# Gathers by a table of token numbers in place of scatters, and a routing stage in a new order, in a four-layer transformer kernel

## The chip, the core and the metric

The kernel runs on one core of a Trainium2 chip. The metric is the device time of one execution in microseconds (us), lower is better. Five engines run side by side and meet at semaphores: TensorE (PE; its weight loads are listed as PEld), VectorE (DVE), ScalarE (ACT), GpSimd (POOL) and SyncE (SP), whose queue issues most DMAs. POOL issues the indirect DMAs, which take row numbers from a tile.

## What is computed

The input x holds 4 batches of 256 tokens of 256 floats; `ctx` has the same shape. Cut to its core, the reference is:

```
x = x + product_of_fp8_rounded(layernorm(x), ctx)      # blocks of 128 scaled to 448, rounded
x = x + experts(layernorm(x))                          # router: top 4 of 64, weights from a softmax;
                                                       # expert: silu(t @ Wg) * (t @ Wu) @ Wd, 96 wide
x = x + causal_attention(layernorm(x), ctx, ctx)       # 16 heads of 16
x = x + ternary_ffn(x)                                 # 256 -> 1024 -> 256, int8 activations
```

## The kernel before

One program holds a stream of instructions for each engine. It has three stages.

**Stage A** handles the four batches (two tiles of 128 tokens each) in a loop `i = 0..5` that is written out by hand in every engine's stream. On VectorE (from line 1528) `quantize(b)` normalizes a batch and rounds it to fp8 steps, `add_products(b)` adds the product that TensorE's `products(b)` made and takes the statistics of the second norm, `norm(b)` writes the router's input `x1n`, `choose(b)` copies the logits out of PSUM and finds the four experts of every token (`onehot`), and `place(b)` turns TensorE's `ranks(b)` (how many earlier tokens chose the same expert) into `slot`, a row number in a buffer of 64 x 96 slots in HBM. GpSimd adds up `onehot` (`pair4`, `chosen`), and then scatters each token four times: 32 indirect DMAs of 128 rows of 1 KB from `x1n` to the HBM tensor `slot_rows` (line 606). SyncE first writes zeros over all 6.3 MB of `slot_rows` (line 440), loads 48 of the 64 experts' weights, and waits for all scatters (`rows_scattered`) before it loads the first expert's rows.

**The expert stage** runs 64 experts through a software pipeline, step `s` of the loop doing `turn_rows(s)`, `gate_up(s-1)` and `down(s-3)` on TensorE. SyncE's `load_rows` (line 458) reads the 96 rows of each expert from `slot_rows` into `xe` (8 buffers), four steps ahead; `store_rows` (line 464) writes the result `ye` (4 buffers) to `expert_rows`. The rest of the queue of SyncE carries the weights of experts 48 to 63, `ctx` a second time and the weights of the last layer. While this runs, GpSimd splits the keys of all four batches into three bf16 parts (lines 619 to 630) and prepares tables and values for attention (lines 634 to 650); TensorE turns the first two batches' keys in steps 32 to 47 (`turn_keys`), and VectorE makes the ternary weights in steps 50 to 61.

**The last stage** begins when GpSimd has finished that work and the last `expert_rows` store has landed: `gather(0)` fetches each token's four results by indirect DMA (line 679), and attention and the last layer follow in an order written out in the table `AT`.

## Time and profile before

| | |
|---|---|
| median of 3 runs | 417.54 us (416.62 to 417.69) |
| the profiled execution | 419.7 us, of which the span of its instructions is 417.9 us |
| busy in the span | PE 60%, DVE 67%, ACT 46%, POOL 38% |
| mean granted TensorE clock | 0.892 |

An engine's row gives when a group of instructions started, how long it was busy, its line, and in brackets how long the engine had stood idle and what released it. A DMA issue on SPq is time of the queue, not of the transfer.

### The profile page before, as it was taken

What the parts mean: (1) busy time and instruction counts of PE and PEld (TensorE: products, weight loads), DVE (VectorE), ACT (ScalarE), POOL (GpSimd) and SP (SyncE); (2) the same over time, 40 slices, a digit from 0 to 9 for tenths busy, and PEclk for the clock granted to TensorE, in tenths of its full rate; (3) what the DMA queues carried; (4) which work ended last, traced back from release to release, by engine and by line L of the source; (5) the groups of instructions that cost most, each with busy time, mean ns of one, the idle gap of its engine ahead of it and who ended that gap; (6) DMA issues with size and microseconds to landing.
All of it is one profiled execution on the core that took longest, in us unless ns stands there. A gap on an engine that the chain in (4) does not pass through costs nothing. (4 is left out here: it accounts for less than half of the span.)

```text
span 417.9 us, 7678 instructions
## 1 busy us (share of the span) xinstructions
PE 249.7 (60%) x2551; PEld 200.5 (48%) x2556; DVE 279.3 (67%) x781; ACT 193.5 (46%) x412; POOL 159.1 (38%) x177
## 2 busy tenths in 40 slices
PE   0123342520598899999843368968778787581513
PEld 0011231410576799798743347755566565360302
DVE  3778899841032345569657675788977889768773
ACT  1133212220242343564253055647966984967562
POOL 2222157777000460539767278771211040122000
PEclk9999999999998999999985659998969999966556
DMA  7999999422699758745424430300000000000000
GB/s 244 387 359 281 300 317 337 141 80 100 192 276 295 235 150 234 234 120 147 114 77 121 171 89 14 101 3 2 2 0 27 2 2 3 27 0 0 27 0 26
DMA packets 43878, 54.70 MB, mean 131 GB/s; under 512 B 3776, under 2 KB 40896, under 8 KB 43840
## 3 DMA queue, kind: packets, MB, share of 16 engines
q1 hardware_dynamic: 40768, 45.82, 37.0%
q0 software_dynamic: 3072, 8.39, 6.2%
q8 instruction: 21, 0.34, 0.4%
q14 instruction: 17, 0.14, 0.1%
HBM read 36.37 MB, written 17.83 MB: 130 GB/s over the span
## 5 line engine op out<-in xcount | busy, mean ns | idle before, releaser
L852 PE MATMUL bank<-xeT,arena 128*96 128x96 f32 x512 | 56.6, 256 | 0.0
L1567 DVE TENSOR_TENSOR hTe<-sg,bank 96x96 f32<-96x96 f32 x64 | 15.9, 248 | 53.9 <-PE bank L862 36.5
L852 PEld LDWEIGHTS bank<-xeT,arena 128*96 128x96 f32 x512 | 51.2, 172 | 0.3 <-ACT xeT L1186 0.2
L679 POOL DMA_INDIRECT arena<-expert_rows,slot x32 | 33.1, 1033 | 21.3 <-issue 11.8
L1016 PE MATMUL bank<-arena 96*128 96x128 bf16 x192 | 34.9, 234 | 10.3 <-ACT arena L1255 9.8
L1186 ACT COPY xeT<-bank 128x192 f32<-128x192 f32 x64 | 20.4, 319 | 43.3 <-PE bank L842 43.1
L862 PE MATMUL bank<-arena,hTe 96*96 96x256 f32 x128 | 40.0, 396 | 0.4 <-DVE ye L1576 0.4
L606 POOL DMA_INDIRECT slot_rows<-x1n,slot x32 | 31.6, 989 | 19.4 <-DVE slot L1526 9.8
L1752 DVE TENSOR_REDUCE snm<-bank 128x2 f32<-128x512 f32 (+1 forms) x48 | 31.8, 687 | 10.0 <-PE bank L991 9.5
L842 PE MATMUL bank<-ident_f,xe 96*128 96x96 f32 x128 | 22.4, 259 | 25.6 <-DMA xe<-slot_rows 25.5
L990 PE MATMUL bank<-arena 96*128 96x128 bf16 (+1 forms) x128 | 26.2, 276 | 16.0 <-DVE snm L1752 9.0
L842 PEld LDWEIGHTS bank<-ident_f,xe 96*128 96x128 f32 x128 | 18.0, 148 | 36.2 <-issue 21.7
L1018 PE MATMUL bank<-arena 128*128 128x128 bf16 x192 | 34.8, 233 | 0.0
L1255 ACT ACTIVATE arena<-bank 128x512 f32<-128x512 f32 x48 | 27.6, 596 | 11.2 <-PE bank L1020 9.7
L1576 DVE COPY ye<-bank 96x256 f32<-96x256 f32 x64 | 26.3, 412 | 5.0 <-DMA expert_rows<-ye 4.5
L1020 PE MATMUL bank<-ident_b,mask_b 128*128 128x128 bf16 x128 | 27.8, 231 | 0.0
L1192 ACT ACTIVATE sg<-bank 96x96 f32<-96x96 f32 x64 | 15.8, 247 | 25.1 <-PE bank L852 25.1
L1016 PEld LDWEIGHTS bank<-arena 96*128 96x128 bf16 x192 | 19.6, 104 | 15.8 <-ACT arena L1255 12.6
L619 POOL CAST arena<-arena 128x512 bf16<-128x512 f32 x4 | 2.5, 615 | 60.7 <-DMA arena<-in_ctx 36.1
L715 POOL TENSOR_TENSOR arena<-arena 128x1024 f32<-128x1024 f32 x3 | 7.2, 2396 | 47.4 <-ACT arena L1366 47.4
L991 PE MATMUL bank<-mask_b,ident_b 128*128 128x128 bf16 x128 | 24.4, 243 | 0.0
L990 PEld LDWEIGHTS bank<-arena 96*128 96x128 bf16 x128 | 13.8, 108 | 21.9 <-issue 8.1
(243 smaller groups left out, 697.8 us busy)
## 6 DMA issues: line engine op xcount, KB each, us to landing
arena<-in_L_ffn_gate_up_proj SPq DMA_DIRECT2D x6, 1536.0 KB, 17.6
slot_rows<-zero SPq DMA_DIRECT2D x4, 1536.0 KB, 13.4
xe<-slot_rows SPq DMA_DIRECT2D x64, 96.0 KB, 2.8
expert_rows<-ye SPq DMA_DIRECT2D x64, 96.0 KB, 2.3
arena<-in_L_ffn_down_proj SPq DMA_DIRECT2D x6, 768.0 KB, 17.0
arena<-in_L_ffn_gate_up_proj SPq DMA_DIRECT2D x4, 768.0 KB, 5.7
arena<-in_ctx SPq DMA_DIRECT2D x2, 1024.0 KB, 7.4
arena<-in_L_ffn_w SPq DMA_DIRECT2D x4, 512.0 KB, 5.5
```

What stands on the lines that cost most here:

```text
L606: pool.indirect_dma_start(out=xs[0:MAIN, :], out_offset=bass.IndirectOffsetOnAxis(ap=slot[:, t, k:k + 1], axis=0), in_=x1n[:, b, j, :], in ...
L679: pool.indirect_dma_start(out=yg[:, n * D:(n + 1) * D], out_offset=None, in_=ys[0:MAIN, :], in_offset=at[k], bounds_check=MAIN - 1, oob_is ...
L842: ins = pe.transpose(bank[u % 2][:, k * SLOTS:(k + 1) * SLOTS], xe[0:SLOTS, u % XBUF, k * P:(k + 1) * P], ident_f[0:SLOTS, 0:SLOTS])
L852: ins = pe.matmul(bank[2 + u % 2][0:INTER, half * SLOTS:(half + 1) * SLOTS], arena[:, bass.ds(e * EW + (2 * k + half) * INTER, INTER)], xe ...
L862: pe.matmul(bank[6 + u % 2][0:SLOTS, 0:D], hTe[:, u % 2, :], arena[0:INTER, bass.ds(e * EW + KB * 2 * INTER, D)], start=True, stop=True) \
L990: pe.matmul(o, queries(b, qt, h), KT[b][0:SROWS, h * SEQ:h * SEQ + nk], start=True, stop=False)
L1016: pe.matmul(o, KT[b][0:SROWS, h * SEQ + kt * P:h * SEQ + (kt + 1) * P], queries(b, qt, h), start=True, stop=False)
L1018: ins = pe.matmul(o, SEL[:, h * P:(h + 1) * P], shift_b[:, qt, :], start=False, stop=(kt < qt))
L1020: ins = pe.matmul(o, mask_b[:], ident_b[:], start=False, stop=True)
L1255: act.activation(PTb[u % 4], bank[2 + u % 2][:], ACT.Exp).then_inc(sem("exp_done"), 1)
L1576: dve.tensor_copy(ye[0:SLOTS, u % 4, :], bank[6 + u % 2][0:SLOTS, 0:D]).then_inc(sem("y_copied"), 1)
L1752: dve.tensor_reduce(snm[:, c:c + nh], bank[u % 2][:].rearrange("p (h k) -> p h k", h=nh), AX.X, ALU.max, negate=True).then_inc(sem("snm_re ...
```

## The change

- **A table in place of scatters.** `slot_rows` is no longer written with zeros and no token is scattered. SyncE stores each batch's `x1n` once to the HBM tensor `token_rows` (4 DMAs of 256 KB). For each batch, GpSimd (VectorE for the last batch) makes `places` (slot within the expert, one-hot over 96) and ScalarE makes `tokens` (expert one-hot times token number, in two bf16 parts); TensorE multiplies them in `tabulate(b)` into a table of 96 slots x 64 experts of token numbers, which VectorE casts to `ids`. GpSimd then issues one indirect DMA of 96 rows per expert (`fetch(e)`), eight ahead.
- **Stage A in a new order.** ScalarE applies the router's norm (`offset`, scale and bias in one instruction) and copies the logits; TensorE makes the counts that GpSimd made (`count`, `before`); `choose(b)` comes directly after batch b's logits, ahead of `add_products(b+1)`; `place` loses four small instructions, which are done once for all batches behind the loop; the block scales lose two.
- **Keys split elsewhere.** Batches 0 and 1 are split by ScalarE (copies) and VectorE (subtractions) in steps 24 to 39 of the expert stage; batches 2 and 3 stay on GpSimd, batch 2 between the fetches of experts 49 to 63, batch 3 after the last fetch. The whole-tile memsets of the value tiles are replaced by memsets of their upper 16 columns.

The core of the diff:

```
+            for b in range(BATCH):
+                sp.wait_ge(sem("x1n_ready"), TPB * (b + 1))
+                sp.dma_start(xn_rows[b * SEQ:(b + 1) * SEQ, :].rearrange("(j p) d -> p j d", p=P), x1n[:, b]) \
+                    .then_inc(sem("rows_stored"), 16)
...
-            for s in range(LEAD):
-                load_rows(s, s, False)
-            sp.wait_ge(sem("stage_a_done"), 1)
+            sp.wait_ge(sem("flag_ready"), 1)
+            sp.wait_ge(sem("xT_ready"), 1)
...
+            def fetch(e):
+
+                if e >= XBUF:
+                    pool.wait_ge(sem("xT_ready"), e - XBUF + 1)
+                pool.indirect_dma_start(out=xe[0:SLOTS, e % XBUF, :], out_offset=None, in_=xn_rows,
+                                        in_offset=bass.IndirectOffsetOnAxis(ap=ids[:, e:e + 1], axis=0),
+                                        bounds_check=TOKENS - 1, oob_is_err=False) \
+                    .then_inc(sem(f"rows_loaded{e % XBUF}"), 16)
...
+            made = sem("values_made")
+            pool.wait_ge(sem("rows_stored"), 16 * BATCH)
+            pool.wait_ge(sem("ids_ready"), 1)
+            for e in range(EXPERTS):
+                fetch(e)
+                if e == XBUF - 1:
+                    pool.memset(head_of[:], 0.0).then_inc(made, 1)
+                if XBUF <= e < XBUF + P // HEADS:
+                    i = e - XBUF
+                    pool.wait_ge(made, i + 1)
+                    pool.affine_select(out=head_of[:], in_=head_of[:], compare_op=ALU.not_equal, fill=1.0, base=-HEADS * i,
+                                       pattern=[[-1, HEADS]], channel_multiplier=1).then_inc(made, 1)
+                if e >= KEYS_LATE and e % 2 == 1:
+                    late_keys(2, (e - KEYS_LATE) // 2)
 
             pool.wait_ge(sem("y_done"), VALUE_FREE)
-            made = sem("values_made")
-            pool.memset(head_of, 0.0).then_inc(made, 1)
+            for n in range(8):
+                late_keys(3, n)
             pool.memset(shift_b, 0.0).then_inc(made, 1)
...
             ctx_steps(0)
-            for i in range(BATCH + 2):
-                if 1 <= i <= BATCH:
+            for i in range(BATCH + 1):
+                if 1 <= i:
                     add_products(i - 1)
-                if i == BATCH:
-                    norm(i - 1)
-                if i >= 2:
-                    choose(i - 2)
+                if i < BATCH:
+                    normalize(i)
+                if 1 <= i:
+                    offsets(i - 1)
+                if i < BATCH:
+                    block_scales(i)
+                if 2 <= i:
+                    place(i - 2)
                 if i < BATCH:
                     quantize(i)
-                if i >= 2:
-                    place(i - 2)
                 if i + 1 < BATCH:
                     ctx_steps(i + 1)
-                if 1 <= i < BATCH:
-                    norm(i - 1)
...
+                if 1 <= i:
+                    choose(i - 1)
+            weigh_choices()
+            place(BATCH - 1)
```

On GpSimd, from the second batch's scatters to the first work of the expert stage, the program before holds:

```order
L573 TENSOR_TENSOR arena<-arena 128x512 [waits ctx_steps]
L575 TENSOR_TENSOR arena<-arena 128x512 [waits ctx_rounded]
L584 TENSOR_TENSOR pair<-onehot 128x256 [waits onehot_ready]
L587 TENSOR_TENSOR pair<-pair 128x128 [waits chosen_steps]
L594 TENSOR_TENSOR pair<-pair 128x64 [waits chosen_steps]
L597 TENSOR_TENSOR chosen<-pair,chosen 128x64 [waits chosen_steps]
L606 DMA slot_rows<-x1n,slot 6144x256 [waits slot_ready,chosen_ready]
L606 DMA slot_rows<-x1n,slot 6144x256 x7
```

and now, over the same stretch and into the fetches (`xe` is the tile of gathered rows, `ye` lends its space to `places`):

```order
L574 TENSOR_TENSOR arena<-arena 128x512 [waits ctx_steps]
L576 TENSOR_TENSOR arena<-arena 128x512 [waits ctx_rounded]
L587 TENSOR_SCALAR ye<-iota_s,rank 128x96 [waits ranks_summed]
L587 TENSOR_SCALAR ye<-iota_s,rank 128x96 x7
L596 DMA xe<-token_rows,ids 96x256 [waits ids_ready,rows_stored,table_step]
L596 DMA xe<-token_rows,ids 96x256 x7
L639 MEMSET head_of 128x16
L596 DMA xe<-token_rows,ids 96x256 [waits xT_ready]
L643 AFFINE_SELECT head_of<-head_of 128x16 [waits values_made]
```

The eight scatters of every batch are gone from between the batches, and the 64 fetches stand behind the whole of stage A.

On VectorE, one batch's turn in the middle of stage A held, from the router's norm on (`x1n`) to the next rounding:

```order
L1483 TENSOR_SCALAR x1n<-x,mv,rstd 128x256 [waits dve_chain]
L1460 SCALAR_TENSOR_TENSOR x<-bank,coef,x 128x128 [waits fp8_product]
L1470 BN_STATS stats<-x 128x6 [waits x1_ready]
L1490 COPY logits<-bank 128x128 [waits logits_ready]
L1495 MAX top<-logits 128x8 [waits logits_copied]
L1502 TENSOR_TENSOR onehot<-iota_e,idxf 128x256 [waits dve_chain]
L1432 TENSOR_SCALAR arena<-x,mv,rstd 128x256 [waits onehot_ready]
L1418 TENSOR_SCALAR arena<-arena 128x512 [waits x_scaled]
```

and holds now, over one such turn (rows between are left out in both):

```order
L1563 SCALAR_TENSOR_TENSOR x<-bank,coef,x 128x128 [waits fp8_product,onehot_ready]
L1573 BN_STATS stats<-x 128x6 [waits x1_ready]
L1531 TENSOR_SCALAR arena<-x,mv,rstd 128x256 x2
L1585 SCALAR_TENSOR_TENSOR offset<-mv,rstd 128x2 [waits dve_chain]
L1613 TENSOR_TENSOR rk<-onehot,bank 128x256 [waits rank_ready]
L1517 TENSOR_SCALAR arena<-arena 128x512 [waits x_scaled,ranks_summed]
L1593 MAX top<-logits 128x8 [waits logits_copied]
L1600 TENSOR_TENSOR onehot<-iota_s,idxf 128x256 [waits dve_chain]
```

The choice of a batch's experts now closes that batch's own turn, where it stood one turn later before, and the write of `x1n` and the copy of the logits have left the engine.

## Rows read from the trace of the kernel before

**Rows 1.** The page: busy time of each engine, share of the span, instructions.

```profile
PE 249.7 (60%) x2551; PEld 200.5 (48%) x2556; DVE 279.3 (67%) x781; ACT 193.5 (46%) x412; POOL 159.1 (38%) x177
```

**Rows 2.** Waits of SyncE's queue: who for whom, us in total, times, longest.

```profile
SPq L458 <- DMA slot_rows<-x1n,slot: 43.1, 1, 43.1
```

**Rows 3.** Timeline of POOL in stage A: start, us busy, line, idle before.

```profile
54.65 1.20 POOL L606 DMA_INDIRECT slot_rows<-x1n,slot  x1 [7.37 <-DVE slot L1526]
...
61.28 0.97 POOL L606 DMA_INDIRECT slot_rows<-x1n,slot  x1 [0.30 <-issue]
...
104.83 0.97 POOL L606 DMA_INDIRECT slot_rows<-x1n,slot  x1 [0.30 <-issue]
```

**Rows 4.** Timeline of DVE in stage A, batches 1 to 3.

```profile
39.28 2.28 DVE L1460 SCALAR_TENSOR_TENSOR x<-bank,coef,x 128x128 f32<-128x128 f32 x8
...
43.21 0.29 DVE L1490 COPY logits<-bank 128x128 f32<-128x128 f32 x1 [0.38 <-PE bank L815]
...
49.23 0.43 DVE L1418 TENSOR_SCALAR arena<-arena 128x512 int32<-128x512 int32 x1 [1.00 <-ACT arena L1155]
...
54.55 0.75 DVE L1483 TENSOR_SCALAR x1n<-x,mv,rstd 128x256 f32<-128x256 f32 x2
55.22 2.28 DVE L1460 SCALAR_TENSOR_TENSOR x<-bank,coef,x 128x128 f32<-128x128 f32 x8
...
61.40 0.98 DVE L1432 TENSOR_SCALAR arena<-x,mv,rstd 128x256 f32<-128x256 f32 x2
...
72.61 2.29 DVE L1460 SCALAR_TENSOR_TENSOR x<-bank,coef,x 128x128 f32<-128x128 f32 x8
...
90.23 0.15 DVE L1548 CAST flag<-flagf 128x1 int32<-128x1 f32 x1
```

**Rows 5.** Timeline of PE in stage A: a wait for POOL, and one batch's logits.

```profile
67.66 0.61 PE L775 MATMUL bank<-ident_b,arena 128*128 128x128 bf16 x4 [5.31 <-POOL arena L575]
...
74.54 1.97 PE L815 MATMUL bank<-gateT,arena 128*128 128x64 f32 x8 [0.68 <-ACT arena L1171]
```

**Rows 6.** Timeline of PE in the expert stage: the transposes of an expert's rows.

```profile
109.26 1.06 PE L842 MATMUL bank<-ident_f,xe 96*128 96x96 f32 x4 [21.19 <-DMA xe<-slot_rows]
...
128.71 0.38 PE L842 MATMUL bank<-ident_f,xe 96*128 96x96 f32 x2 [1.99 <-DMA xe<-slot_rows]
...
157.53 0.33 PE L842 MATMUL bank<-ident_f,xe 96*128 96x96 f32 x2
159.06 0.33 PE L842 MATMUL bank<-ident_f,xe 96*128 96x96 f32 x2
...
201.65 0.33 PE L842 MATMUL bank<-ident_f,xe 96*128 96x96 f32 x2
202.93 0.33 PE L842 MATMUL bank<-ident_f,xe 96*128 96x96 f32 x2
```

**Rows 7.** Timeline of all engines where the expert stage ends (rows of PE and ACT left out).

```profile
207.00 0.42 DVE L1576 COPY ye<-bank 96x256 f32<-96x256 f32 x1 [0.50 <-PE bank L862]
...
210.60 1.10 POOL L679 DMA_INDIRECT arena<-expert_rows,slot  x1 [3.58 <-issue]
```

**Rows 8.** Timeline of POOL in the expert stage: its work beside the experts.

```profile
147.70 0.61 POOL L619 CAST arena<-arena 128x512 bf16<-128x512 f32 x1
148.39 1.16 POOL L621 TENSOR_TENSOR arena<-arena 128x512 f32<-128x512 f32 x1
...
189.29 1.16 POOL L628 COPY arena<-arena 128x512 bf16<-128x512 bf16 x1
...
191.79 5.80 POOL L637 MEMSET arena<- 128x1024 f32 x4
197.74 4.39 POOL L641 TENSOR_SCALAR_AFFINE_SELECT arena<-arena 128x16 bf16<-128x16 bf16 x8
202.19 2.38 POOL L645 COPY arena<-arena 128x2048 bf16<-128x2048 bf16 x1
```

**Rows 9.** One line by itself, the indirect gathers of `expert_rows`: duration ns min/median/max.

```profile
L679 POOL DMA_INDIRECT arena<-expert_rows,slot x32: 996/1002/1476, 210.6 to 269.4; - x32
```

More of the change, by code:

```diff
@@ L759, in ranks @@
                     if b >= 1:
[L760 removed]
+                        pe.matmul(out_j, ident_f[:], before[:], start=True, stop=False)
                     for tt in range(b * TPB, t + 1):
@@ L763, in ranks, with count, turn_weights @@
                             ins = pe.matmul(out_j, before_b[:] if tt == t else ones_b[:], onehot[:, tt, k, :],
-                                            start=(b == 0 and tt == 0 and k == 0), stop=(tt == t and k == TOPK - 1))
+                                            start=(b == tt == k == 0), stop=(tt == t and k == TOPK - 1))
                 ins.then_inc(sem("rank_ready"), 1)
-            def products(b):
+            def count(b):
+                if b >= 1:
+                    pe.matmul(counts, ident_f[:], before[:], start=True, stop=False)
+                for tt in range(b * TPB, (b + 1) * TPB):
+                    for k in range(TOPK):
+                        ins = pe.matmul(counts, ones_b[:], onehot[:, tt, k, :],
+                                        start=(tt == k == 0), stop=(tt == b * TPB + TPB - 1 and k == TOPK - 1))
+                return ins
+            def turn_weights(b):
                 pe.wait_ge(sem("wq_ready"), b + 1)
@@ L817, in router, with tabulate @@
                 ins.then_inc(sem("logits_ready"), 1)
+            def tabulate(b):
+                pe.wait_ge(sem("tokens_spread"), (1 + TPB) * (b + 1))
+                for j in range(TPB):
+                    if b < BATCH - 1:
+                        pe.wait_ge(sem("places_made"), TPB * b + j + 1)
+                    else:
+                        pe.wait_ge(sem("last_places"), j + 1)
+                    for k in range(TOPK):
+                        for v in range(2):
+                            ins = pe.matmul(table, places[b % 2][:, j, k, :], tokens[b % 2][:, v, j, k, :],
+                                            start=(b == j == k == v == 0),
+                                            stop=(b == BATCH - 1 and j == TPB - 1 and k == TOPK - 1 and v == 1))
+                ins.then_inc(sem("table_step"), 1)
             for i in range(BATCH + 2):
@@ L1147, in _ @@
                 if 1 <= i:
-                    act.wait_ge(sem("var2_ready"), i)
+                    act.wait_ge(sem("var_ready"), i + 1)
                     act.activation(rstd[:, (i - 1) * TPB:i * TPB], rstd[:, (i - 1) * TPB:i * TPB], ACT.Sqrt) \
-                        .then_inc(sem("std2_ready"), 1)
+                        .then_inc(sem("std_ready"), 1)
+                    act.wait_ge(sem("offset_ready"), i)
+                    for j in range(TPB):
+                        t = (i - 1) * TPB + j
+                        act.activation(x1n[:, i - 1, j, :], x[:, t, :], ACT.Identity, scale=rstd[:, t:t + 1],
+                                       bias=offset[:, t:t + 1]).then_inc(sem("x1n_ready"), 1)
                 if i < BATCH:
@@ L1199, in _ @@
                         step(s - lag, s - lag, s - lag >= 2)
-            with act.Fori(1, SUM_TURN) as turn:
+            with act.Fori(1, SPLIT_TURN) as turn:
                 for u in range(UNROLL):
@@ new lines, in place, with weigh_choices @@
+                dve.wait_ge(sem("ranks_summed"), b + 1)
+                if b == BATCH - 1:
+                    dve.wait_ge(sem("table_step"), b - 1)
+                    for j in range(TPB):
+                        dve.tensor_tensor(places[b % 2][:, j], iota_s[:].unsqueeze(1).to_broadcast([P, TOPK, SLOTS]),
+                                          rank[:, lo + j, :].unsqueeze(2).to_broadcast([P, TOPK, SLOTS]), ALU.is_equal) \
+                            .then_inc(sem("last_places"), 1)
+            def weigh_choices():
+                then(dve.tensor_tensor(top4[:], top8[:, :, 0:TOPK], top8[:, :, 0:1].to_broadcast([P, TILES, TOPK]),
+                                       ALU.subtract))
+                dve.tensor_scalar(nmax[:], top8[:, :, 0], -1.0, None, ALU.mult).then_inc(sem("nmax_ready"), 1)
@@ L1553, in _ @@
-            dve.tensor_scalar(nmax[:], top8[:, :, 0], -1.0, None, ALU.mult).then_inc(sem("nmax_ready"), 1)
+            then(dve.tensor_scalar(spa[:], idxf[:], float(SPILL - SLOTS), float(MAIN - SLOTS), ALU.mult, ALU.add))
+            then(dve.scalar_tensor_tensor(out=spa[:], in0=rank[:], scalar=float(SLOTS), in1=spa[:],
+                                          op0=ALU.is_ge, op1=ALU.mult))
+            then(dve.scalar_tensor_tensor(out=own[:], in0=idxf[:], scalar=float(SLOTS), in1=rank[:],
+                                          op0=ALU.mult, op1=ALU.add))
@@ L1554, in _ @@
+            then(dve.tensor_tensor(slot[:], own[:], spa[:], ALU.add))
             dve.wait_ge(sem("z_ready"), TILES + 1)
@@ L1582, in _ @@
                         step(s - lag, s - lag, s - lag >= 2)
-            with dve.Fori(1, KEY_TURN) as turn:
+            with dve.Fori(1, SPLIT_TURN) as turn:
                 for u in range(UNROLL):
```

324 lines of the change are left out of this document (180 added, 144 removed).

## Prediction

> **What bounds the kernel now.** I read the page first [rows 1]: no engine is busy for more than 67% of the span, so the limits differ by stage and each has to be found from who waits. The longest single wait of all queues is SyncE's: 43.1 us, for the scatters [rows 2]. On GpSimd the first scatter starts at 54.65 and the last, the 32nd, at 104.83; each is busy 0.97 and follows the one before after 0.30, so one costs 1.27 us of the engine [rows 3]. VectorE finishes the routing at 90.4 [rows 4] and the first expert's transposes start at 109.26 [rows 6]. So stage A ends with GpSimd, some 17 us after VectorE, plus the load of the first rows. GpSimd also holds VectorE up: its fp8 step for batch 3 is queued behind eight scatters, TensorE waits 5.31 us for it [rows 5], and VectorE's turn from one product to the next takes 17.4 us there (55.22 to 72.61) against 15.9 in the turn before (39.28 to 55.22) [rows 4].
>
> From 109.26 to 202.93 TensorE sets the pace: 1.28 us per expert (201.65 to 202.93), 1.53 where keys are turned (157.53 to 159.06) [rows 6]. With 16 steps of 1.53 and 47 of 1.28 the 63 steps would take 84.6 us; they take 93.7. The 9 us between are the slower start and waits for rows behind big loads, such as the 1.99 us at 128.71 [rows 6]. The last result is copied at 207.4, and the first gather of the last stage starts at 210.60 after 3.58 us of waiting [rows 7], which is the store landing, since GpSimd's own work had ended before. Behind that gather stand 417.9 - 210.6 = 207.3 us that the change leaves alone. So the time is the start of that gather plus 207.3, and I price three terms: when the first fetch starts, how long fetches and GpSimd's other work take from there, and how long TensorE's path takes beside it.
>
> **Term 1, stage A.** The 32 scatters, GpSimd's sums and the 6.3 MB of zeros go. VectorE is what is left. Its undisturbed turn of 15.9 us loses the write of x1n, 0.75, and the copy of the logits, 0.29 [rows 4]; six small instructions of 0.15 to 0.2 (four in `place`, two in the block scales) make 1.1. The placing itself, some 1.4, moves into the 1.0 us in which VectorE waited for ScalarE's scaling [rows 4], so 1.0 more goes. Against it, `offset` adds 0.2, and the choice now waits for its own batch's logits: TensorE's 1.97 us [rows 5] stand ahead of the next product, of which the ctx steps on VectorE cover 0.85. I put this at 1.0 more than the 0.38 that was waited before. Turn: 15.9 - 0.75 - 0.29 - 1.1 - 1.0 + 0.2 + 1.0 = 14.0. The first product stands at 39.28 [rows 4]; with batch 0's choice ahead of it and its own turn shortened, I get 39.9. Two turns on, batch 3's product starts at 67.9. From there the tail is a chain with little in parallel: product, statistics, offset 3.9; ScalarE's norm, transposes, copy, TensorE's logits (1.97 of it), copy 5.3; choice 1.9; ranks 1.1; sum of ranks 1.5; two comparisons over 384 elements 1.1; 16 small matmuls 0.7; cast 0.4; with semaphores 0.5, together 16.4. That gives 84.3. GpSimd's work now falls beside VectorE's in every turn: 24 comparisons of 96 elements (2 to 3 us a batch) and the ctx steps. Where they met before, VectorE's normalizing took 0.98 to 1.09 where it takes 0.73 alone; I add 2.2 for such meetings. **First fetch at 86.5**, bounds 84 and 90. The stores of x1n cost nothing: batch 3's is written some 10 us before `ids` is, and a 256 KB store needs a few us. ScalarE's exponentials fall beside the fetches' first landing.
>
> **Term 2, GpSimd behind the first fetch.** This is the new thing: before, SyncE's queue issued row loads in 0.4 us each; now GpSimd spends one indirect DMA per expert. No fetch of 96 rows is in the trace. Those of 128 rows cost 0.97 + 0.30 = 1.27 as scatters [rows 3] and 1.00 + 0.30 = 1.30 as gathers [rows 9]. If the cost is all fixed, it stays at 1.30; if the 0.97 goes by rows, 96 make 0.73 + 0.30 = 1.03. Between these ends I take 1.20, nearer to the row of the same kind. Then:
> - 64 fetches x 1.20 = 76.8
> - eight affine selects between fetches 8 to 15: 4.39 [rows 8] plus their waits, 5.1
> - keys of batch 2, eight instructions: 5.9 as at 147.70 to 153.6, where six take 0.61 and two 1.16 [rows 8]. They now fall beside VectorE's ternary work, where a copy of this size took 1.16 (189.29) instead of 0.61 [rows 8]: 8.5
> - keys of batch 3, after the last fetch: 5.9
> - shift memset 0.3, the copy to SEL 2.38 [rows 8], four memsets of half the old size (5.80 for four [rows 8], so 0.75 each) with four copies of 0.6: 5.4; flag and start 0.3: together 8.4
>
> Sum 104.7. **The last stage's first gather by this path: 86.5 + 104.7 = 191.2.** Saved against before: two batches of keys and 5.80 - 3.0 of memsets; but these lay beside TensorE's work and were not on the path, so they only count because GpSimd now is.
>
> **Term 3, TensorE's path beside it.** From the first fetch: landing 2.4, as the page gives for the median scatter, 63 steps, then 7.7 from the last transposes (202.93) to the gather (210.60) [rows 6, 7]. The steps are at least 84.6 and were 93.7. Rows are now fetched eight experts ahead instead of four, and do not queue behind the weight loads on SyncE, so I take away the waits for rows and keep the slow start and half of the waits for stores: 89.5. Sum 99.6, gather at 186.1. Keys of batches 0 and 1 cost nothing here: ScalarE has two short instructions in each step of 1.28, and one copy of some 0.6 more still fits beside TensorE's work; if it did not, those 12 steps would cost some 0.3 each, 4 us.
>
> GpSimd's path is the later by 5 us, so it sets the end: 191.2 + 207.3 = 398.5 us of span. Against the span's 417.9 that is -19.4. The profiled execution was 419.7 and the median of the runs 417.54, 0.4 below the span; from this, 398 us for the median.
>
> **A rule that speaks against the change.** At 61.28 a scatter was issued while VectorE ran a tensor_scalar from SBUF to SBUF (61.40, 0.98 us): the scatter took its usual 0.97 [rows 3, 4]. The Trainium skill (SBUF — State Buffer, section on the doors into SBUF, "DVE blocks DMA") says that a DMA issued from GpSimd has its descriptors written through a port that VectorE's faster copy modes lock, so that it waits until VectorE's instruction ends. By that rule the scatter should have grown, and the row shows VectorE's instruction growing instead; by the row a fetch keeps its price and the time is 398.
>
> **The rivals.**
> - *Rows set the price of a fetch (1.03).* Then GpSimd's sum is 104.7 - 10.9 = 93.8, below TensorE's 99.6, and the gather comes at 186.1: 393 us. For it: each row is a descriptor to be written. Against it: scatter and gather, with different work per row, differ by only 0.03. Chance 0.22.
> - *A fetch costs as much as a gather or more (1.30 to 1.50).* 6.4 to 19 us on top: 404 to 417. For it: the gathers' longest is 1.476 [rows 9], and each fetch from the eighth on also waits for a semaphore. Chance 0.14.
> - *Fetches starve, and it ends slower.* One mechanism: GpSimd's fetches held by VectorE, which in each expert's step copies for 0.42 us [rows 7] and multiplies for a shorter time. If each fetch lost one such copy and more, at 1.7 us, the sum would be 136.7, the gather at 223.2, and the time 430. It decides from the point where the gather is back at 210.6: 210.6 - 86.5 - 27.9 = 96.2 for 64 fetches, 1.50 each. The skill's rule above is this case's reason; the row at 61.28 speaks against it. Chance 0.03.
> - *The end of the scatters was not the limit, and little changes.* If early expert weights landed late, TensorE would wait for them. SyncE waits for scatters with its loads long issued [rows 2], and 6.3 MB fewer are ahead of them. Chance 0.01.
>
> **How the numbers follow.** GpSimd's path at 1.12 to 1.30 (394 to 405) has 0.60, and is the likeliest: 398. The range has to hold 8 in 10: from 390 (rows set the price and TensorE's steps near their least of 84.6, or stage A at 84) to 406 (fetch at 1.30, first fetch at 88). A difference of 0.3%, about 1.3 us, is what a measurement of this kernel can tell from none. Faster by more than that: 0.96; within it: 0.01; slower: 0.03.
>
> **What would show it.** Right: the first fetch at 84 to 90; a row of GpSimd's fetches at 0.8 to 1.0 busy with 0.3 of idle; no wait of SyncE for scatters; TensorE's transposes waiting for `xe` in the stretch of the affine selects and in the last sixteen experts; the first gather of `expert_rows` directly behind GpSimd's last value copy with no wait for a store. Wrong: a wait of that gather for the store (then TensorE's path is the longer one); fetches of over 1.2 busy; batch 3's product on VectorE later than 72. The weakest steps are the price of a fetch (64 times in the sum) and the tail of stage A, where I add up eleven pieces of which only some have a row.

## The result, and the profile after

The changed kernel takes 402.2 us (median of 4 runs, 401.7 to 403.8) where the kernel before took 417.1 on the same chip: a ratio of 0.964 (95% interval 0.960 to 0.968). A second set on another chip gave 401.9 us and 0.960 (0.956 to 0.964). The forecast was 398 with a range of 390 to 406. The profiled execution took 402.4 us, its span was 399.9; before they were 419.7 and 417.9.

The page: engines as in [rows 1], and the costliest group that GpSimd has (line, operands, count | busy, mean ns of one | idle before).

```profile
PE 256.3 (64%) x2655; PEld 207.9 (52%) x2655; DVE 270.3 (68%) x760; ACT 208.5 (52%) x451; POOL 183.1 (46%) x203
...
L596 POOL DMA_INDIRECT xe<-token_rows,ids x64 | 64.3, 1005 | 31.8 <-issue 15.5
```

Again no engine is full. GpSimd is busy 24 us longer: the fetches take 64.3, where the scatters took 31.6, and half of its key work is gone. SyncE's 43.1 us for the scatters [rows 2] are gone; ahead of the expert stage its waits in the same view are now for `x1n` and for the first expert's transposes (its longer waits come later, for `ye` and in the last layer):

```profile
SPq L461 <- ACT x1n L1207: 21.0, 2, 12.5
SPq L471 <- PE bank L880: 16.3, 1, 16.3
```

Timeline of VectorE in stage A, against [rows 4]: the products of batches 1, 2 and 3, the wait for batch 2's logits, and the cast that makes `ids`.

```profile
39.84 2.29 DVE L1563 SCALAR_TENSOR_TENSOR x<-bank,coef,x 128x128 f32<-128x128 f32 x8
...
54.19 2.29 DVE L1563 SCALAR_TENSOR_TENSOR x<-bank,coef,x 128x128 f32<-128x128 f32 x8
...
65.32 0.35 DVE L1593 MAX8 top<-logits 128x8 f32<-128x64 f32 x2 [1.73 <-ACT logits L1234]
...
67.31 2.29 DVE L1563 SCALAR_TENSOR_TENSOR x<-bank,coef,x 128x128 f32<-128x128 f32 x8
...
84.52 0.22 DVE L1658 CAST ids<-bank 96x64 int32<-96x64 f32 x1 [0.92 <-PE bank L851]
```

The turn is 14.35 and 13.12 us where it was 15.9 and 17.4; batch 3's product stands at 67.3 in place of 72.6. So 5.3 us are won up to there; the first expert's transposes stand 20.5 us earlier (below), so the other 15.2 are won behind it, where GpSimd's scatters ran until 105.8 and the load of the first rows stood behind them. Timeline of GpSimd: the first fetches, an affine select between two fetches, the last fetches, and the end of its own work before the last stage's first gather, against [rows 3, 7, 8].

```profile
85.75 1.21 POOL L596 DMA_INDIRECT xe<-token_rows,ids  x1 [8.69 <-DVE ids L1658]
87.27 0.96 POOL L596 DMA_INDIRECT xe<-token_rows,ids  x1 [0.31 <-issue]
...
97.13 0.21 POOL L643 TENSOR_SCALAR_AFFINE_SELECT head_of<-head_of 128x16 bf16<-128x16 bf16 x1
97.50 1.00 POOL L596 DMA_INDIRECT xe<-token_rows,ids  x1 [0.17 <-POOL head_of L643]
...
170.23 1.61 POOL L596 DMA_INDIRECT xe<-token_rows,ids  x1 [0.16 <-issue]
172.15 1.58 POOL L596 DMA_INDIRECT xe<-token_rows,ids  x1 [0.30 <-PE bank L880]
...
180.33 1.01 POOL L596 DMA_INDIRECT xe<-token_rows,ids  x1 [0.30 <-issue]
181.34 0.99 POOL L631 CAST arena<-arena 128x512 bf16<-128x512 f32 x1
...
188.67 1.88 POOL L653 COPY arena<-head_of 128x2048 bf16<-128x2048 bf16 x1
...
194.01 0.60 POOL L658 COPY arena<-arena 128x512 f32<-128x512 f32 x1
194.78 1.06 POOL L687 DMA_INDIRECT arena<-expert_rows,slot  x1 [0.16 <-issue]
```

The gather follows the last value copy with 0.16 of idle, where it waited 3.58 for a store before [rows 7]: GpSimd's queue now decides when the last stage begins. The first expert's transposes stand at 88.73, 20.5 us ahead of [rows 6], and the gather only 15.8 ahead of [rows 7]: 4.7 us were given back in between. Behind the gather 205.1 us follow, before 207.3. Timeline of TensorE, against [rows 6], in the stage of the experts:

```profile
88.73 0.56 PE L880 MATMUL bank<-ident_f,xe 96*128 96x96 f32 x2 [4.32 <-DMA xe<-token_rows,ids]
...
91.67 0.53 PE L880 MATMUL bank<-ident_f,xe 96*128 96x96 f32 x2
91.99 1.49 PE L890 MATMUL bank<-xeT,arena 128*96 128x96 f32 x8
96.29 0.58 PE L880 MATMUL bank<-ident_f,xe 96*128 96x96 f32 x2 [2.81 <-DMA xe<-token_rows,ids]
...
113.70 0.64 PE L900 MATMUL bank<-arena,hTe 96*96 96x256 f32 x2 [1.98 <-DVE ye L1689]
...
182.18 0.33 PE L880 MATMUL bank<-ident_f,xe 96*128 96x96 f32 x2
183.63 0.39 PE L880 MATMUL bank<-ident_f,xe 96*128 96x96 f32 x2
```

For 63 steps it takes 94.9 us, before 93.7. I call "loss" what the steps take over 1.28 us (the first 32 and the last 15) and 1.53 (the 16 with keys); it is 9.4 us in the first 32 steps and 0.9 in the rest. SyncE issues the late weights in four groups of 1.1 MB, the first two between 89.37 and 91.5. Beside them the fourth expert's rows come at 96.29, though their fetch was issued by 91, and later VectorE waits for stores of `ye` and TensorE for VectorE (113.70). The products also run at half the usual pace up to about 100 (1.49 us for the eight of an expert, 0.84 afterwards); trickle_all below shows that such a start costs 3.3 us by itself. The same stretch by windows (columns: busy time and instructions of each engine, granted TensorE clock, DMA share, GB/s):

```profile
88.00:100.00 12.00, 7.73 (x44) 6.89 (x45) 1.09 (x4) 2.33 (x8) 9.61 (x14) 1.00 0.90 249
100.00:115.00 15.00, 13.02 (x123) 11.59 (x122) 5.81 (x20) 5.64 (x20) 11.93 (x17) 1.00 0.90 264
115.00:130.00 15.00, 13.57 (x125) 11.95 (x124) 5.97 (x21) 5.78 (x21) 9.69 (x11) 1.00 0.85 252
130.00:154.00 24.00, 24.00 (x245) 21.86 (x244) 15.30 (x47) 15.67 (x49) 16.37 (x18) 1.00 0.72 219
```

### The profile page after: what moved, and what is told of

It is laid out like the page before. It is cut to its first block and busy times, and to the rows that moved or that the text cites. A ratio compares the mean times of both kernels' runs of the same rounds, so it can differ in the third digit from the quotient of the medians.

```text
span 399.9 us, 7846 instructions
## 1 busy us (share of the span) xinstructions
PE 256.3 (64%) x2655; PEld 207.9 (52%) x2655; DVE 270.3 (68%) x760; ACT 208.5 (52%) x451; POOL 183.1 (46%) x203
## 5 line engine op out<-in xcount | busy, mean ns | idle before, releaser
L596 POOL DMA_INDIRECT xe<-token_rows,ids x64 | 64.3, 1005 | 31.8 <-issue 15.5
L1680 DVE TENSOR_TENSOR hTe<-sg,bank 96x96 f32<-96x96 f32 x64 | 16.0, 249 | 39.3 <-PE bank L900 31.6
L900 PE MATMUL bank<-arena,hTe 96*96 96x256 f32 x128 | 39.2, 389 | 3.8 <-DVE ye L1689 3.8
L1055 PE MATMUL bank<-arena 96*128 96x128 bf16 x192 | 33.6, 229 | 9.9 <-ACT arena L1354 9.3
L1029 PE MATMUL bank<-arena 96*128 96x128 bf16 (+1 forms) x128 | 26.1, 276 | 15.8 <-DVE snm L1879 9.2
L1057 PE MATMUL bank<-arena 128*128 128x128 bf16 x192 | 33.4, 228 | 0.0
L1354 ACT ACTIVATE arena<-bank 128x512 f32<-128x512 f32 x48 | 27.6, 596 | 10.8 <-PE bank L1059 9.3
L1261 ACT ACTIVATE sg<-bank 96x96 f32<-96x96 f32 x64 | 15.8, 246 | 25.4 <-PE bank L890 25.4
L1059 PE MATMUL bank<-ident_b,mask_b 128*128 128x128 bf16 x128 | 26.9, 226 | 0.0
L587 POOL TENSOR_SCALAR ye<-iota_s,rank 128x96 bf16<-128x96 f32 x24 | 14.9, 639 | 20.5 <-DVE rank L1618 20.5
```

The source lines that it names most:

```text
L596: pool.indirect_dma_start(out=xe[0:SLOTS, e % XBUF, :], out_offset=None, in_=xn_rows, in_offset=bass.IndirectOffsetOnAxis(ap=ids[:, e:e + ...
L900: pe.matmul(bank[6 + u % 2][0:SLOTS, 0:D], hTe[:, u % 2, :], arena[0:INTER, bass.ds(e * EW + KB * 2 * INTER, D)], start=True, stop=True) \
L1029: pe.matmul(o, queries(b, qt, h), KT[b][0:SROWS, h * SEQ:h * SEQ + nk], start=True, stop=False)
L1055: pe.matmul(o, KT[b][0:SROWS, h * SEQ + kt * P:h * SEQ + (kt + 1) * P], queries(b, qt, h), start=True, stop=False)
L1057: ins = pe.matmul(o, SEL[:, h * P:(h + 1) * P], shift_b[:, qt, :], start=False, stop=(kt < qt))
L1059: ins = pe.matmul(o, mask_b[:], ident_b[:], start=False, stop=True)
```

## The experiments

All start from the changed kernel. Times are medians; the ratio is to the kernel before on the same chip. Of one execution I compare stretches inside it, since two profiled executions of the unchanged file had their gather at 194.78 and 196.62 (loss in the first 32 steps 9.4 and 11.1). The first fetch is steady (85.6 to 86.0 in all runs that leave stage A alone); in the loss and the gather a difference of under 2 us between two executions shows nothing by itself. No run put the scatters back or the old order of stage A, so how the gain divides between those two is read from the two traces and not from an experiment.

| run | us | ratio (95%) | first fetch | loss, first 32 / rest | last transposes | gather |
|---|---|---|---|---|---|---|
| after_again | 401.88 | 0.960 (0.956 to 0.964) | 85.8 | 11.1 / 1.1 | 185.7 | 196.6 |
| fetch_48 | 403.59, one run | | 87.4 | 9.7 / 1.3 | 185.8 | 196.9 |
| memsets_back | 404.46 | 0.967 (0.963 to 0.971) | 85.7 | 9.1 / 1.0 | 183.4 | 196.6 |
| values_on_act | 398.94 | 0.954 (0.950 to 0.958) | 85.6 | 11.4 / 1.2 | 185.7 | 193.5 |
| norm_on_dve | 404.97 | 0.966 (0.962 to 0.970) | 87.2 | 11.2 / 0.9 | 187.2 | 198.6 |
| keys_on_pool | 413.93 | 0.989 (0.985 to 0.992) | 86.0 | 11.9 / 10.8 | 196.3 | 206.4 |
| loads_spread | 407.5 | 0.974 (0.969 to 0.978) | 85.8 | 15.9 / 1.1 | 190.3 | 201.6 |
| loads_later | 410.25 | 0.979 (0.975 to 0.983) | 85.7 | 19.3 / 0.8 | 193.4 | 205.1 |
| loads_act_queue | 402.52 | 0.963 (0.958 to 0.969) | 85.8 | 9.6 / 0.9 | 183.9 | 195.2 |
| loads_trickle | 402.25 | 0.963 (0.959 to 0.967) | 85.8 | 9.6 / 2.1 | 185.2 | 196.5 |
| trickle_values | 398.76 | 0.955 (0.951 to 0.959) | 85.7 | 6.5 / 2.3 | 182.1 | 189.5 |
| trickle_all | 396.3 | 0.948 (0.944 to 0.952) | 85.7 | 3.3 / 6.9 | 183.4 | 190.9 |

**after_again**: the file as it is, for comparison with the runs of the second set.

> The changed kernel as it is, once more, so that the three others have its time on their own chip. Both theories: 402 us (401 to 404), ratio to the kernel before 0.960 to 0.968.

**fetch_48**: what sets the price of a fetch?

```
-  out=xe[0:SLOTS, e % XBUF, :] ... ap=ids[:, e:e + 1]
+  out=xe[0:SLOTS // 2, e % XBUF, :] ... ap=ids[0:SLOTS // 2, e:e + 1]
+  pool.memset(xe[:], 0.0)      # once, before the first fetch
```

> The changed kernel with each fetch of 48 rows instead of 96; the other 48 rows of each expert's buffer are left out (zeros, written by one GpSimd memset of some 3 us ahead of the first fetch), so half of the experts' input is missing. If a fetch's price is fixed, it stays at 0.96 us busy with 0.30 of idle, and from first fetch to first gather of the last stage it takes the same 109 us less what the lighter transfers save. If the price goes by rows, a fetch takes 0.5 to 0.7 us busy.

The same group of the page for this kernel:

```profile
L596 POOL DMA_INDIRECT xe<-token_rows,ids x64 | 62.1, 970 | 25.8 <-issue 16.7
```

Half the rows save 35 ns of 1005. The price is fixed at these sizes, and the rival in which 96 rows cost 1.03 falls. Half the bytes of the fetches also leave the loss of the first 32 steps where it was (9.7), so it is not the rows' own traffic that makes them late.

**memsets_back**: the value tiles are cleared whole again, four memsets of 1024 elements and four of 32 in place of four of 512.

```
+  for b in range(BATCH): pool.memset(VA[b], 0.0)
-  pool.memset(vb[:, :, HD:VCOLS], 1.0)
+  pool.memset(vb[:, :, HD:HD + 1], 1.0)
```

> The changed kernel with one part undone: the four value tiles are again zeroed whole by GpSimd (four memsets of 1024 elements, 1.45 us each) before their column of ones and values are written; GpSimd's work behind the last fetch grows by some 4.3 us. If GpSimd's tail sets the start of the last stage, the first gather moves from 194.8 to 199 and the time grows by 4 us (ratio to the kernel before 0.974). If the last store of expert rows or TensorE's path sets it, nothing changes (0.964).

Timeline of GpSimd in this kernel:

```profile
190.30 3.63 POOL L656 MEMSET arena<- 128x1024 f32 x4
...
196.64 1.06 POOL L690 DMA_INDIRECT arena<-expert_rows,slot  x1 [0.15 <-issue]
```

From the last fetch to the gather it takes 16.6 us in place of 14.45: what GpSimd is given there, the gather pays, with 0.15 of idle left. The four memsets took 3.63, not the 5.80 of [rows 8], where VectorE was busy with its ternary work; that is probably why it is less than I expected. The time alone would not show it: 0.967 against 0.964 and 0.960, with intervals that overlap, and a gather at 196.6 as in after_again.

**values_on_act**: the copy to SEL (in four parts) and the four value copies move to ScalarE, one behind each of the last eight experts; GpSimd keeps the memsets.

```
-  pool.tensor_copy(SEL..., head_of...)
-  pool.tensor_copy(vb[:, :, 0:HD], ctx_c...)
+  for s in range(EXPERTS - UNROLL, EXPERTS):
+      (the steps of s)
+      values(s - (EXPERTS - UNROLL))   # act.copy of a part of SEL, or of one batch's values
```

> The changed kernel with the table SEL (four copies) and the four value copies made by ScalarE in the steps 56 to 63 of the expert stage, one per step, instead of by GpSimd behind the last fetch; GpSimd keeps the memsets. If GpSimd's tail sets the start of the last stage, the gather comes when the last store lands, at 191.0 to 191.5 instead of 194.8, and the time falls by 3.5 us (398.6, ratio 0.956). If it is the store's landing that sets it already, nothing changes. If the eight copies slow ScalarE's own part of the experts, TensorE's steps 56 to 63 grow over 1.28 us and the gain shrinks by that.

```profile
190.57 1.92 POOL L654 MEMSET arena<- 128x512 f32 x4
193.53 1.06 POOL L682 DMA_INDIRECT arena<-expert_rows,slot  x1 [1.03 <-issue]
```

The tail is 11.4 us, and GpSimd is idle for 1.03 before the gather, which comes 7.8 us after the last transposes, as 7.7 before [rows 6, 7]. So GpSimd's shorter tail handed the limit to the store of the last `ye`; the gather did not come at 191 as expected because the loss was 2 us larger in this execution than in the first of the unchanged file. Its ratio is below the two of the changed kernel by 0.006 (the intervals touch) and 0.011 (they do not).

**norm_on_dve**: the router's norm is VectorE's again; `offset` goes.

```
-  act.activation(x1n[...], x[...], ACT.Identity, scale=rstd..., bias=offset...)
-  dve.scalar_tensor_tensor(out=offset..., ...)
+  dve.tensor_scalar(x1n[:, b, t - lo, :], x[:, t, :], mv[:, t, 0:1], rstd[:, t:t + 1],
+                    ALU.subtract, ALU.mult)
```

> The router's norm stands on VectorE again (one tensor_scalar of 256 columns for each of the eight tiles, 0.75 us each in the kernel before), everything else of the change is kept; the small offset product of the four batches and ScalarE's eight Identity passes are gone. Theory A (stage A is bound by VectorE's stream, so a batch's turn pays the norms in full): the turn grows by 2 x 0.75 less the offset's 0.1, by about 1.3 us, the first fetch starts at 85.75 + 4 x 1.3 = 91, and the time is 407 us. Theory B (part of VectorE's turn is waiting for the logits by way of ScalarE, 1.05, 0.93, 1.73 and 4.07 us; norms made on VectorE fill these waits and reach TensorE no later): the first fetch moves by under 2 us and the time by as much, 402 to 404. If the first fetch moves by x, the first gather moves by x within half a microsecond under both theories.

The first fetch moved by 1.4 us (87.23 against 85.82), the size that B has, and the gather by 2.0. But B's mechanism holds in the last batch only. VectorE's wait for the last logits shrank from 4.07 us to 2.95; the three before it stayed what they were (1.05, 0.93 and 1.73 against 1.04, 0.93 and 1.72), and the choices of batches 1 to 3 came 1.1, 1.7 and 1.1 us later. Theory A had the price wrong: the two norms of a batch overlap and take 0.73 us together, not twice 0.75, less 0.16 for the offset. Timeline of VectorE in norm_on_dve:

```profile
44.75 0.73 DVE L1581 TENSOR_SCALAR x1n<-x,mv,rstd 128x256 f32<-128x256 f32 x2
...
78.17 0.23 DVE L1589 MAX8 top<-logits 128x8 f32<-128x64 f32 x1 [2.95 <-ACT logits L1229]
```

So each turn pays its norms in full, some 0.57 us, and only the last batch's fall into a wait. The median is 3.1 us higher (the span of the traced executions 2.3), with intervals that overlap.

**keys_on_pool**: GpSimd splits the keys of batches 0 and 1 again, one instruction behind each fetch of experts 24 to 39.

```
+  if SPLIT_TURN * UNROLL <= e < SUM_TURN * UNROLL:
+      early_keys(e // UNROLL - SPLIT_TURN, e % UNROLL)   # the eight steps of a batch, on GpSimd
```

> The splitting of the keys of batches 0 and 1 is GpSimd's again, its sixteen operations (about 0.6 to 1.2 us each, some 13 us in all) one behind each of the fetches of experts 24 to 39; VectorE and ScalarE have them no longer. Theory A (GpSimd's queue is the bound over the whole stage of the experts, as the 1.20 us terms of the forecast took it): last fetch and first gather 13 us later, time 415. Theory B (before expert 48 TensorE is the bound, with 1.53 us for an expert against GpSimd's 1.27, so GpSimd has 0.26 us to spare for each expert there, and fetches run up to eight experts ahead of TensorE): the sixteen steps take 1.27 + 0.8 = 2.1 us against TensorE's 1.53, so 16 x 0.55 = 9 us are lost of which the lead of eight experts hides a part; last fetch and first gather later by 3 to 8 us, time 405 to 410. TensorE waits for the rows (rows of experts) from about expert 35 on under both.

```profile
118.17 0.96 POOL L596 DMA_INDIRECT xe<-token_rows,ids  x1 [0.32 <-issue]
124.85 0.61 POOL L640 CAST arena<-arena 128x512 bf16<-128x512 f32 x1 [5.72 <-DMA arena<-in_ctx]
```

12 us on the time, more than B and nearly A; the gather is 9.8 us later than in after_again, between the two. I had left out that GpSimd would stand 5.72 us for the context, with the next fetches behind it. The lead over TensorE was used up there and a second time under batch 2's keys: the loss in the last 31 steps is 10.8. With this one part undone in this way 72% of the gain is gone (0.989 against 0.960).

**loads_spread, loads_later, loads_act_queue**: three other ways to send the same late weights.

```
# loads_spread: eight groups of two experts, every second store
-  if s % 4 == 0 and s // 4 <= LATE_LOADS:
+  if s % 2 == 1:
# loads_later: the four groups once eight experts' rows are turned
-  sp.wait_ge(sem("xT_ready"), 1)
+  sp.wait_ge(sem("xT_ready"), XBUF)
# loads_act_queue: the four groups by ScalarE, after its steps 1, 3, 5 and 7
+  if s in (1, 3, 5, 7): act.dma_start(...); act.dma_start(...)
```

> The changed kernel with the weights of experts 48 to 63 loaded in eight pieces of 576 KB, one per two steps in steps 5 to 19, instead of four of 1152 KB, of which two leave at once. If these loads crowd out the fetched rows and the stores (TensorE's gaps at 91.7 to 96.3, 110.7 to 114.2, 118.0 to 120.2 and 124.0 to 126.3, together 7 us over its pace), and fetches follow TensorE in lockstep, so that a gap is passed on to the end, the time falls by 2 to 4 us (399, ratio 0.957). If GpSimd's own chain of fetches sets the end throughout, gaps at the start are absorbed and the time stays (0.964).

> SyncE issues the late experts' weight loads only when the rows of the first eight experts have been turned, some 10 us later than now; nothing else moves. Theory A (the first rows come late since they stand behind two pairs of weight loads in the DMA engines; that idle time is lost for good, since TensorE then sets the pace until about expert 48): the gap of 4.62 us after the first experts' transposes is gone, the half-speed stretch behind it too, last transposes and first gather 2 to 5 us earlier, time 398 to 400. Theory B (the traffic has to pass at some point and takes as much from the stores of the experts' outputs later, as it did when the loads were spread): the gap moves to 105 to 125 as waits for the stores of the outputs, the gather within 1.5 us of 194.8, or later, time 401 to 405.

> The four late groups keep their size and nearly their time, but ScalarE issues them on its own queue (after its copies for experts 1, 3, 5 and 7, about 0.5 us of ScalarE's time for each of eight issues), so that the outputs' stores no longer stand behind them in SyncE's. Theory A (order in one queue is what made the stores late): no wait of VectorE for the stores, though rows may still be late as in the kernel as it is (they were on another queue all along): last transposes 181 to 183, time 399 to 402. Theory B (the DMA engines are full, 0.9 to 1.08 busy, and what queue a transfer stands in changes little; four groups within 10 us are as bad as the spread ones): stores late by 2 to 4 us several times, and time 404 to 409.

My first theory, that spreading helps, fell at once: eight groups one on another kept the DMA engines at 0.97 to 0.99 from 100 to 130, and VectorE waited for stores of `ye` five times for more than a microsecond, 1.27 to 3.13 us. loads_later shows the mechanism alone. Its first gap is gone, as its theory A says, and its stores then stand behind the groups, as B says:

```profile
114.16 0.42 DVE L1689 COPY ye<-bank 96x256 f32<-96x256 f32 x1 [13.70 <-DMA expert_rows<-ye]
```

`ye` has four buffers, so one store that is late stops the experts. On ScalarE's queue the groups do not stand ahead of the stores; VectorE still waits 2.29, 1.13, 1.15 and 2.47 us for them and the time is that of the changed kernel. TensorE's first wait for rows behind the groups moved with them, from 96.29 to 99.45 (2.15 us), though groups and fetches are on different queues in both kernels. So it is not the order in a queue alone; that the DMA engines themselves are the limit there is what the share suggests (1.08 between 100 and 115, a full load by these records).

**loads_trickle, trickle_values, trickle_all**: small pieces at the rate that is left over.

```
# loads_trickle: one expert's weights behind every second store, 16 times
+  n = s - LEAD
+  if n >= 0 and n % 2 == 0 and n // 2 < LATE_LOADS:
+      load_experts(EARLY + n // 2, EARLY + n // 2 + 1, "late_experts_loaded")
# trickle_values: and values_on_act
# trickle_all: five of them with the first five experts' rows, and the context by batches
+  for e in range(5):
+      sp.wait_ge(sem("xT_ready"), e + 1)
+      load_experts(EARLY + e, EARLY + e + 1, "late_experts_loaded")
+  WEIGHTS_BEHIND = (0, 2, 4, 6, 8, 10, 16, 18, 20, 22, 24)
+  CTX_BEHIND = (12, 14, 38, 42)
```

> The sixteen late experts' weights are loaded one expert at a time (288 KB in all, two transfers), a pair behind the stores of the outputs of experts 0, 2, 4 up to 30, in place of four groups of four experts, the first two of them ahead of every store. Theory A (TensorE's 1.28 us for an expert is the pace of the whole stage, and it loses some 9 us to rows and stores that stand behind 1.1 MB groups): one pair in 2.56 us asks for 112 GB/s beside 150 GB/s of rows and outputs, together under the 285 GB/s that the full stretches reach, so nothing queues long: TensorE's gaps up to 130 shrink from 9.4 to under 3 us, last transposes near 178 to 180, first gather near 190 to 192, the end of GpSimd's queue keeping it; time 396 to 399. Theory B (as when the groups were spread or put off, any weight load among the stores makes them late, since they share SyncE's one queue): gaps of 2 to 4 us at the outputs' stores again, gather at 196 or later, time 403 to 408.

> The same one-expert loads, and the value copies and the SEL copy on ScalarE as in the run values_on_act. Theory A: with GpSimd's tail gone the first gather follows the last transposes by 7.8 us, so the gain of the loads comes through in full: last transposes near 178 to 180, first gather near 187, time 392 to 395. Theory B: as for the single change, 403 or more, less 1 to 3 us: 401 to 406.

> On top of trickle_values: five experts' weights go out one by one with the first five experts' rows, before any output is stored, the other eleven behind stores 0 to 10 and 16 to 24, and the context comes back batch by batch (256 KB behind stores 12, 14, 38 and 42) in place of 1 MB behind store 11. Theory A (what stalls TensorE is one large transfer ahead of a row fetch: in trickle_values its idle steps, 3.78 at 113.9 and 2.73 at 117.7, stood behind the 1 MB context): these two are gone, what is left over 1.28 and 1.53 us an expert between 88.7 and 130 is under 3 us in place of 5.6, last transposes at 178 to 180, first gather at 186 to 188, time 394 to 397. Theory B (what counts is the sum of bytes in the stretch, the DMA engines being 0.84 to 1.00 busy there whatever the order): the idle steps only move, last transposes 181 to 184, time 398 to 402.

loads_trickle freed the start (TensorE busy 10.7 of the 12 us from 88 to 100, against 7.7), but the 1 MB context, issued at 111.45, then did what the weights had done:

```profile
118.68 0.38 PE L875 MATMUL bank<-ident_f,xe 96*128 96x96 f32 x2 [3.04 <-DMA xe<-token_rows,ids]
```

The time did not move, alone or with the values on ScalarE (0.955 against 0.954). The table has the gather of trickle_values 4 us ahead of that of values_on_act, but the traced execution of the one is the fastest of its six and that of the other the second longest; the medians are 0.2 us apart. With the context in pieces too, TensorE has no gap from 98.34 to 165: the windows of trickle_all are

```profile
100.00:115.00 15.00, 15.00 (x143) 13.38 (x142) 6.92 (x24) 6.78 (x24) 12.10 (x18) 1.00 0.91 268
115.00:130.00 15.00, 15.00 (x144) 13.57 (x143) 7.73 (x25) 8.57 (x28) 11.37 (x12) 1.00 0.88 263
```

From 100 to 130 about as many bytes pass at about the same DMA share as in the changed kernel (268 and 263 GB/s against 264 and 252), without a stall, and TensorE turns expert 32 at 132.88 instead of 139.06. That settles theory A against B for this stretch: what is left of the loss, 3.3 us, all lies before 98.34, where TensorE runs slowly with hardly a wait. But the gain was lost again on GpSimd, by my own placing of the third context piece behind store 38:

```profile
149.63 0.97 POOL L599 DMA_INDIRECT xe<-token_rows,ids  x1 [0.30 <-issue]
154.04 0.61 POOL L614 CAST arena<-arena 128x512 bf16<-128x512 f32 x1 [3.44 <-DMA arena<-in_ctx]
```

and behind it GpSimd had fourteen fetches and eight key instructions to do (to 182.3), with TensorE now waiting for it (7 waits for rows, 4.0 us). At 396.3 us and 0.948 it is still the best version I ran. An earlier third piece, and batch 2's key copies on ScalarE, are the next step; that was not tried.

## Why the prediction was right, and where its terms were off

*What bounds the kernel.* Right: the scatters had held up stage A, and the time followed the gather's start. Over the two executions of the changed kernel and its eleven variants the rest behind the gather took 203.9 to 206.2 us, so the 207.3 was some 2 too high. GpSimd's own queue there shows 0.7 of them (the gap in its gathers is 7.13 in place of 7.42, and the fourth batch's gathers start 48.9 after the first one against 49.6); where the other 1.5 lie I did not settle.

*Term 1, first fetch at 86.5.* It was 85.75. First product 39.84 (39.9), batch 3's 67.31 (67.9), the two turns 14.35 and 13.12 (14.0 each). The tail took 18.4 us, about my 16.4 plus the 2.2 that I had set aside for meetings with GpSimd: the sum was right, the reason not, which is luck. GpSimd's comparisons took 4.0 to 5.7 us a batch, not 2 to 3, without being on the path. The missing 2 us are steps of the tail that I had priced too low: the ranks took 1.8 (from 78.90 until VectorE read them at 80.74) and not 1.1, the last matmuls 1.2 (VectorE read them at 84.52) and not 0.7, and from the end of the cast to the fetch passed 1.0. VectorE's 4.07 us for the last logits are no part of it: from the offset to the logits it took 5.5 us, and 5.3 were in the sum. norm_on_dve prices one part of the term: 1.4 us of first fetch for eight norms.

*Term 2, GpSimd's path of 104.7.* It was 109.0 (85.75 to 194.78). Piece by piece: a fetch takes 0.96 + 0.30 = 1.27, not 1.20, so 4.5 us more; the affine selects 0.21 each between two fetches, about 1 us in all instead of 5.1 (the 4.39 for eight of [rows 8] had been measured back to back, each behind the one before, and here the wait lies under a fetch); batch 2's keys some 6 to 7 instead of 8.5; the tail from the last fetch's end to the gather 13.4 instead of 14.3. Together these are some 2.5 us less. What was missing is a term: fetches that wait for TensorE to free a buffer, 5.1 us, in three late spots near 115, 121 and 127 and at 1.53 instead of 1.27 a step from 141 on. And four fetches at 170 to 179 took 1.33 to 1.61, 2.0 us more than four others.

*Term 3, TensorE's path of 99.6.* The step that failed is "I take away the waits for rows", from 93.7 to 89.5. The steps took 94.9. Rows no longer queued on SyncE, but they came late all the same. With 2.98 for the landing (2.4) and 7.8 for the end (as values_on_act shows; 7.7) TensorE's path is 105.7, and the gather by it at 191.4: 3.4 us ahead of GpSimd's, not 5. The two paths are one up to expert 49: with rows eight ahead, GpSimd is held at TensorE's pace there, and its own work counts only from 156 on. So my picture of GpSimd's path as one free sum was too simple. What TensorE loses more in the first 32 steps comes through in full: loads_later lost 8.2 us more there than after_again and had its gather 8.4 later, and between the two executions of the unchanged file both differences are 1.8. Taking the loss away would bring less than its 9.4 us: GpSimd waited 5.1 for buffers in all, so with its list as it is the gather could come at 189.7 at the earliest (an estimate from these two numbers).

*A sign that failed.* I had expected TensorE to wait for `xe` beside the affine selects and in the last sixteen experts. It waited for rows three times, at 88.73, 90.02 and 96.29, and never again: GpSimd's lead of eight experts lasted to the last fetch at 180.33, 3.3 us ahead of the last transposes. GpSimd is the later path only by its list behind that fetch, 13.4 us, against the 7.8 that TensorE's end takes.

*The sum.* Span 398.5 forecast, 399.9 measured: the gather 3.6 later, the rest 2.2 shorter. The other 2.7 of the 4.2 us by which the median missed come from how a profiled execution stands to its median: I took 0.4 below the span, as it was before, and here the median is 2.3 above. That the spans agree to 1.4 us is in part luck. Two errors of opposite sign cancel in it, and the traced execution of the kernel before lay 2 us above its medians (419.7 against 417.5 and 417.1), that of the changed kernel at its median (402.4 against 402.2). Between medians the change saved 14.9 us in the first set and 16.7 in the second, where I had forecast 19.4 of span.

*The rule against the change.* By the row at 61.28 a fetch would keep its price beside VectorE. It did so beside the copies of `ye` (0.96 to 1.0 up to 170), but not beside the ternary work of the last experts. At 170.23 and 172.15 fetches took 1.61 and 1.58 where 0.96 is usual, beside VectorE's ternary tensor_scalars over 1024 float elements, of which one took 1.33 instead of 0.69:

```profile
169.30 1.33 DVE L1742 TENSOR_SCALAR arena<-arena 128x1024 f32<-128x1024 f32 x1
170.55 0.41 DVE L1689 COPY ye<-bank 96x256 f32<-96x256 f32 x1
```

The Trainium skill's "DVE blocks DMA" (SBUF — State Buffer, section "SBUF: two separate sides") describes such a lock as one that holds GpSimd up, and says of the ports that whichever instruction starts first keeps them; here both sides took longer at once, and the sum is 2 us over the whole kernel. No run removed the ternary work, so that it is the cause is argued and not shown.

*The rivals.* Rows set the price: fell (fetch_48). A fetch at 1.30 or more: the price came out at 1.27, between this and the forecast. Starving by VectorE: about 2 us, far from 1.50 for each. The end of the scatters not the limit: fell with the first fetch.

## What to carry to other kernels

When loads are moved from a queue that only issues to an engine that also computes, its whole list from the first load on is a path: write it beside the consumer's, and find from which item on it runs free; only what stands behind that item costs. In this kernel a load that was not urgent delayed those that were, whichever of two queues issued it. Smaller pieces at the same rate made it worse (loads_spread); smaller pieces at the rate that the urgent transfers leave over took the stalls away (trickle_all up to 165). And each such repair shows the next limit at once, so look where the saved time would go before trusting it.

## What the runs showed of the hardware

- An indirect fetch of 48, 96 or (as a scatter) 128 rows of 1 KB cost GpSimd 0.97, 1.0 and 0.97 us (the first two are means of 64), and 0.30 of idle, or 0.17 when the instruction ahead was one of its own: about 1.27 us at any of these sizes.
- Transfers of one queue came late beside large ones of another. GpSimd's fetch and SyncE's weights are two queues, and the fetch issued by 91 was used at 96.29, with the DMA share at 1.08 between 92 and 96. The Trainium skill (DMA: Bandwidth & Descriptors, "Queues, rings and completion order") says that an engine changes between queues packet by packet. I would conclude from it that a fetch beside a load waits little; the trace, with 4.62 us from one expert's rows to the next, does not agree, and no run tells why.
- TensorE can run slowly while the records give a granted clock of 1.00: the eight products of an expert took 1.49 us at 91.99, in a stretch (88 to 100) with 1.00, and 0.84 from 101 on. In trickle_all it was so for the first four experts, until 98. In loads_trickle the same products took 1.49 at 122.29, and there the records give 0.50 from 122 to 126, the lower of the clock's two levels; the 1.49 at 91.99 is the pace of that level.
- What followed an idle stretch. After TensorE's idle 1.98 us before 113.70 (the changed kernel) the products took 0.84, as before it. After the 3.04 us of idle before 118.68 (loads_trickle) they took 1.07, 1.49 and 1.49, and after the 11.35 before 114.72 (loads_later) 1.49, 1.49 and 1.01, with clocks of 0.77 from 115 to 130 and 0.64 from 100 to 115. An expert's step at the slow pace took some 2.45 us instead of 1.28.
